# A GNN layer with residual and layer norm: more source columns gathered row by row, a part of the rows by ScalarE's queue

**Profile.** The page is one execution under the profiler, slowest core; times in us unless marked ns, Lnnn a source line. Parts: engine busy times, 40 slices in busy tenths (PEclk is TensorE's granted clock), DMA queues, the critical chain, the costliest instruction groups (busy, mean ns, idle before and its releaser), DMA issues. The chain is left out here.

```text
span 738.6 us, 17566 instructions
## 1 busy us (share of the span) xinstructions
PE 690.7 (94%) x4440; PEld 579.8 (79%) x4521; DVE 685.3 (93%) x1505; ACT 652.7 (88%) x1429; POOL 557.0 (75%) x590
## 2 busy tenths in 40 slices
PE   1999999999999999999999999999999999999940
PEld 1788888888888888888888888888888888888830
DVE  4799999999999999999999999999999999999960
ACT  1699999999999999999999999999999999999970
POOL 6777777777777777777777777777777777777776
PEclk9999999999999999999999999999999999999995
DMA  6755675766666655665675665575576566563422
GB/s 157 250 181 172 210 252 182 233 223 223 212 206 216 227 196 182 232 228 177 217 245 177 228 233 179 200 254 188 178 255 208 197 227 215 177 225 113 163 105 95
DMA packets 43030, 148.43 MB, mean 201 GB/s; under 512 B 15264, under 2 KB 17986, under 8 KB 30387
## 3 DMA queue, kind: packets, MB, share of 16 engines
q1 hardware_dynamic: 22289, 110.87, 41.1%
q0 software_dynamic: 18528, 36.42, 18.2%
q10 hardware_dynamic: 2112, 0.01, 0.2%
HBM read 84.71 MB, written 64.30 MB: 202 GB/s over the span
## 5 line engine op out<-in xcount | busy, mean ns | idle before, releaser
L588 ACT ACTIVATE node_z<-node_z,shift,scale 128x128 f32<-128x128 f32 x735 | 303.4, 489 | 0.0
L916 POOL DMA_INDIRECT out<-edge_z,out_t x196 | 191.6, 978 | 59.8 <-issue 58.6
L890 POOL DMA_INDIRECT dst_x<-in_x,dst_t x187 | 176.7, 945 | 57.0 <-issue 54.9
L890 POOL DMA_INDIRECT src_x<-in_x,src_t x180 | 171.4, 952 | 54.9 <-issue 51.5
L457 PEld LDWEIGHTS out_ps<-w_out,node_u 128*128 128x128 f32 x1568 | 206.7, 192 | 6.8 <-ACT node_u L570 0.7
L457 PE MATMUL out_ps<-w_out,node_u 128*128 128x128 f32 x1568 | 206.8, 275 | 4.1 <-ACT node_u L570 0.2
L694 DVE BATCH_NORM_STATS2 stats<-node_z 128x6 f32<-128x256 f32 x392 | 149.7, 424 | 1.8
L673 DVE TENSOR_TENSOR node_xT<-turned_ps,node_xT 128x512 fp32r<-128x512 f32 x196 | 134.4, 686 | 8.5 <-ACT node_xT L562 2.0
L570 ACT ACTIVATE node_u<-pre_ps,b_u 128x512 f32<-128x512 f32 x196 | 134.2, 685 | 3.1 <-PE pre_ps L425 2.9
L689 DVE TENSOR_TENSOR node_z<-out_ps,node_x 128x512 f32<-128x512 f32 x196 | 133.1, 679 | 1.7 <-PE out_ps L457 1.6
L562 ACT ACTIVATE node_xT<-turned_ps 128x512 fp32r<-128x512 f32 x196 | 115.1, 587 | 7.2 <-PE turned_ps L417 7.2
(11 more groups left out here) (95 smaller groups left out, 965.3 us busy)
## 6 DMA issues: line engine op xcount, KB each, us to landing
node_x<-in_x SPq DMA_DIRECT2D x49, 1024.0 KB
out<-node_z SPq DMA_DIRECT2D x48, 1024.0 KB, 4.1
src_x<-in_x SPq DMA_DIRECT2D x936, 0.5 KB
same<-goes_on SPq DMA_DIRECT2D x24, 256.0 KB
out<-edge_z,out_t POOLq DMA_INDIRECT x196
dst_x<-in_x,dst_t POOLq DMA_INDIRECT x187
src_x<-in_x,src_t POOLq DMA_INDIRECT x180
out<-node_z SPq DMA_DIRECT2D x1, 832.0 KB
```

What stands on the lines that cost most here:

```text
L588: scaled = act.activation(z, z, ACT.Identity, bias=shift[:, t % 2, b:b + 1], scale=scale[:, t % 2, b:b + 1])
L890: pool.indirect_dma_start(to[:, j, :], None, x[:, :], bass.IndirectOffsetOnAxis(ap=index[:, c + j:c + j + 1], axis=0)).then_inc(done, 16)
L916: pool.indirect_dma_start(out[:, :], bass.IndirectOffsetOnAxis(ap=index[:, j:j + 1], axis=0), rows[:, j, :], None, bounds_check=N - 1, oob ...
```

**Starting point.**

- time, median of 3 runs: 741.0 us (740.84 to 741.17)
- profiled execution: time, span: 740.23 us, 738.6 us
- PE, DVE, ACT, POOL busy: 94%, 93%, 88%, 75%
- GpSimd's idle time put down to "issue", before scatters, destination and source gathers: 58.6, 57.3, 53.4 us
- ScalarE's waits for VectorE's `edge_pre`, 49 times: 29.7 us
- ScalarE's waits for TensorE's `edge_ps`, 47 times: 14.1 us
- ScalarE's first four loads, issued at the start: time of an issue: 0.44 to 0.53 us

**Reference program.**

```python
edge_input = concatenate([x[src], x[dst]], axis=-1)
h = relu(edge_input @ msg_w1 + msg_b1)
message = h @ msg_w2 + msg_b2
messages = segment_sum(message, dst, num_segments=100000)
u = relu(concatenate([x, messages], axis=-1) @ upd_w1 + upd_b1)
y = x + u @ upd_w2 + upd_b2
out = (y - mean(y)) / sqrt(var(y) + 1e-5)        # over the 128 features of a row
```

**Change tried.** The row-by-row columns are now those of ten groups (8, 12, ..., 44) in place of seven, each spread over four steps. In each of these steps the sync engine issues 22 rows and ScalarE 10, 40 steps in all. ScalarE loads its 10 row numbers into registers at the start of the step, ahead of the edge relu, and issues one DMA after a block that it normalises: 4 in the run of five blocks, 3 in each run of four, none in the run of two. TensorE waits for both parts of the column. GpSimd gathers three columns fewer, since `by_row` follows the list.

```diff
-BY_ROW_STEPS = (24, 20, 24, 20, 20, 20)
-BY_ROW_LAST = 42
+BY_ROW_STEPS = (22, 22, 22, 22)
+BY_ACT_STEPS = (10, 10, 10, 10)
+
+BY_ACT_RUNS = (3, 0, 4, 3)
+BY_ROW_FIRST, BY_ROW_LAST = 8, 44
...
-    BY_ROW = [g for g in range(len(BY_ROW_STEPS), BY_ROW_LAST + 1, len(BY_ROW_STEPS))]
+    BY_ROW = [g for g in range(BY_ROW_FIRST, BY_ROW_LAST + 1, len(BY_ROW_STEPS))]
...
                         k = BY_ROW.index(t - 1)
-                        pe.wait_ge(src_by_row[k % 2], 16 * P * (k // 2 + 1))
+                        pe.wait_ge(src_by_row[k % 2], 16 * sum(BY_ROW_STEPS) * (k // 2 + 1))
+                        pe.wait_ge(src_by_act[k % 2], 16 * sum(BY_ACT_STEPS) * (k // 2 + 1))
...
-            def normalise(t, blocks, last=False):
+            def numbers_of(t):
+
+                for k, g in enumerate(BY_ROW):
+                    part = t - (g - len(BY_ACT_STEPS))
+                    if 0 <= part < len(BY_ACT_STEPS):
+                        if part == 0:
+
+                            act.wait_ge(turned, turn_place[g - AHEAD + 1, "src"] + 1)
+                        c, n = QUAD * g + QUAD - 1, BY_ACT_STEPS[part]
+                        first = sum(BY_ROW_STEPS) + sum(BY_ACT_STEPS[:part])
+                        _, index = nc.values_load_multi_w_load_instructions(
+                            list_rows[c % P:c % P + 1, c // P, SRC, first:first + n], engines=[mybir.EngineType.Activation],
+                            min_val=0, max_val=N - 1, skip_runtime_bounds_check_because="it is the number of a row of x")
+                        return [(src_x[first + p:first + p + 1, g % AHEAD, QUAD - 1, :], i, src_by_act[k % 2])
+                                for p, i in enumerate(index)]
+                return []
+
+            def gather_by_row(rows, n):
+                for _ in range(min(n, len(rows))):
+                    to, i, done = rows.pop(0)
+                    act.dma_start(to, x[bass.ds(i, 1), :]).then_inc(done, 16)
+
+            def normalise(t, run, rows=None, last=False):
                 act.wait_ge(shift_done, t + 1)
-                for b in blocks:
+                left = BY_ACT_RUNS[run]
+                for b in ACT_RUNS[run]:
                     z = block_of(t, b)
                     scaled = act.activation(z, z, ACT.Identity, bias=shift[:, t % 2, b:b + 1], scale=scale[:, t % 2, b:b + 1])
+                    if rows and left:
+
+                        gather_by_row(rows, 1)
+                        left -= 1
                 if last:
                     scaled.then_inc(act_normed, 1)
...
+                if t == 1:
+                    act.wait_ge(lists_in, 16 * 6)
+                rows = numbers_of(t)
                 if has_edges(t - 1):
                     edge_relu(t - 1)
...
                 if has_nodes(t - 2):
-                    normalise(t - 2, ACT_RUNS[2])
+                    normalise(t - 2, 2, rows)
...
                 if has_nodes(t - 2):
-                    normalise(t - 2, ACT_RUNS[3], last=True)
+                    normalise(t - 2, 3, rows, last=True)
...
                 if has_nodes(t - 1):
-                    normalise(t - 1, ACT_RUNS[0])
+                    normalise(t - 1, 0, rows)
...
                 if has_nodes(t - 1):
-                    normalise(t - 1, ACT_RUNS[1])
+                    normalise(t - 1, 1, rows)
```

More of the change, by code:

```diff
@@ L58, in gnn_resnorm @@
     REST_ROWS = E - P * (COLS - 1)
-    assert 0 < REST_ROWS <= 2 * BY_ROW_STEPS[1] and sum(BY_ROW_STEPS) == P
-    BY_ROW = [g for g in range(len(BY_ROW_STEPS), BY_ROW_LAST + 1, len(BY_ROW_STEPS))]
-    assert BY_ROW[-1] <= BY_ROW_LAST and BY_ROW_LAST + 4 < GROUPS - 1
+    assert 0 < REST_ROWS <= 2 * BY_ROW_STEPS[1] and sum(BY_ROW_STEPS) + sum(BY_ACT_STEPS) == P
+    assert len(BY_ACT_STEPS) == len(BY_ROW_STEPS)
+    BY_ROW = [g for g in range(BY_ROW_FIRST, BY_ROW_LAST + 1, len(BY_ROW_STEPS))]
+    assert BY_ROW_FIRST >= AHEAD and BY_ROW_LAST + 4 < GROUPS
     assert E % SPLIT == 0 and N < FAR
@@ L205, in gnn_resnorm @@
         scattered = sems("scattered", EDGE_RING)
-        src_by_row, rest_by_row = sems("src_by_row", 2), sem("rest_by_row")
+        src_by_row, src_by_act, rest_by_row = sems("src_by_row", 2), sems("src_by_act", 2), sem("rest_by_row")
         turned, turn_copied = sem("turned"), sem("turn_copied")
@@ L649, in step @@
                 if has_nodes(t - 1):
-                    normalise(t - 1, ACT_RUNS[1])
+                    normalise(t - 1, 1, rows)
+                assert not rows
             with nc.allow_non_contiguous_dma(reason="one edge in a partition"):
@@ L661, in _ @@
             edge_relu(GROUPS)
-            normalise(GROUPS - 1, ACT_RUNS[2])
-            normalise(GROUPS - 1, ACT_RUNS[3], last=True)
+            normalise(GROUPS - 1, 2)
+            normalise(GROUPS - 1, 3, last=True)
             deviation(GROUPS)
```

**Outcome.** New time over old: 1.043, so slower.

The changed kernel takes 772.46 us (median of 6 runs, 770.69 to 778.30) against 741.14 us (6 runs): a ratio of 1.043 (95% interval 1.041 to 1.045), 31 us slower.

What follows compares the result with a forecast made beforehand. The prediction took GpSimd's indirect DMAs and the computing engines with their last store to end almost together, GpSimd 2.6 us behind: 741.0 - 2.2 (three gathers fewer) + 0.2 (delay at ScalarE's copy) = 739.0 us, between 737.8 and 750.

Steps and rivals of the forecast that it cites:

- GpSimd and the computing engines end almost together: At the kernel's end: GpSimd's last eight scatters begin at 726.09 us, only 2.6 us behind the last store's landing at 723.50.
- the 3.8 us that three gathers save: On GpSimd: three gathers fewer, 3 x 1.27 us; at most 2.6 us reach the end, gain put at 2.2 us.
- an issue of a row by ScalarE fits under the block beside it: ScalarE's 400 row DMAs: 0.41 us a row against blocks about every 0.4 us; perhaps 0.05 us a row sticks out.
- the loading of the ten numbers: On ScalarE, each step with rows: falls into its 0.59 us wait for the edge sum; no duration of its own given.
- its 0.41 us a row: Sync engine's cost of a row, 8.11 / 20 us, used to judge whether ScalarE's issues fit under its blocks.
- The way to slower that it named: ScalarE's issues 0.1 us longer than a block, seven before the copy, 0.35 us in 40 steps: 753 us; slower overall 0.39.

**Why the prediction was wrong.**

The prediction was 739.0 us, a small gain; the kernel takes 772.46 us, 31 us more than before.

**The main cause** is a detail of the row numbers, not the row DMAs. In the change the sync engine loads 22 numbers from positions 0, 22, 44 and 66 of the list, ScalarE ten from 88, 98, 108 and 118. Loads of many numbers that begin off a multiple of four (16 bytes) are slow on both engines. The sync engine's 22 numbers took 4.66 to 4.82 us from 22 and 66, and 1.80 to 1.99 us from 0 and 44. ScalarE's ten took 2.34 to 2.46 us from 98 and 118 in the first steps, and 1.17 to 1.47 us from 88 and 108. With every load widened to begin and end at a multiple of four, and all the row DMAs kept, they took 1.60 to 1.79 us and 0.95 to 1.27 us, and the kernel took 740.34 us in place of 772.46.

**Each engine's loads are enough to slow the kernel.** With ScalarE's new work left out altogether the kernel still took 768.62 us: the sync engine's step, about 15 us against the 14.07 of the computing engines, used up the queue's lead in 14 steps; from then on stores came late, VectorE waited 28.0 us for them, and the steps averaged 15.1 us. With the sync engine's loads put right and ScalarE's left, the kernel took 812.99 us. In the changed kernel itself the first 14 steps, in which the sync engine isn't behind yet, average 14.54 us by ScalarE's loads, and the later ones 15.02 us, as with the sync engine's loads alone. So the two don't add up, and leaving out ScalarE's part alone brings back only 4 us.

**Step by step.**

- The prediction said that GpSimd and the computing engines end almost together, and that of the 3.8 us that three gathers save at most 2.6 us reach the end. The mechanism holds: with the loads put right, GpSimd stood 2.17 us before the last two groups' scatters, waiting for the last store:

```profile
721.61 0.97 POOL L955 DMA_INDIRECT out<-edge_z,out_t  x1 [0.30 <-issue]
724.76 0.98 POOL L955 DMA_INDIRECT out<-edge_z,out_t  x1 [2.17 <-DMA out<-node_z]
```

  The size was too large. I had put it at 2.2 us; the last scatter began at 733.71 in place of 735.03 us, 1.3 us earlier, and the medians differ by 0.6 us (740.34 and 740.95 on the same chip, a ratio of 0.998 to 1.000). The store landed 0.4 us later than before (719.93 + 3.96 = 723.89), and starting again took 0.9 us.
- It said that an issue of a row by ScalarE fits under the block beside it. Right. With one number loaded and ten rows issued a step, ScalarE's steps stayed at about 14.1 us until the sync engine fell behind. The rows go out about 0.4 us apart, and in the step looked at each begins 0.3 to 0.5 us ahead of the block that it stands behind in the program, so ScalarE's sequencer runs one or two instructions ahead of its blocks. The Trainium skill, in Advanced Engine Details and Errata, section Engine Queue Depths, gives ScalarE a queue of 8 instructions on Trainium2. The one or two seen here lie inside that; no run here tests the depth.
- It let the loading of the ten numbers fall into ScalarE's wait of 0.59 us for the edge sum, at no cost. This is the step that failed. The load sits in ScalarE's own stream right ahead of the edge relu. It begins 0.28 us before the copy ahead of it, the copy and the wait take 1.18 us, and the relu begins 0.10 us after the load's end, so a load of up to 0.28 + 1.18 - 0.10 = 1.36 us hides. From 98 and 118 the load took 2.34 us or more. With ten numbers from there and only one row issued, ScalarE still stood 1.58 us before the relu. From 88 and 108 it took 1.17 to 1.47 us at first, later up to 2.92. With twelve numbers on multiples of four it took 0.95 to 1.27 us and hid throughout.
- I had not taken a duration for the load from the kernel before, where the sync engine's loads of 20 and 24 numbers took 1.38 to 1.78 us. Reading it would not have warned me: all its loads begin at multiples of four, and twelve numbers loaded that way on ScalarE took 0.95 to 1.00 us in all but two steps, which hides.
- What was left out: the sync engine. The prediction used its 0.41 us a row and never added up its step. In the changed kernel that is about 10 us of rows, 3.4 us of gap on average (4.8 and 2.0), and 1.5 us of other issues, 14.9 us in all: more than a step. With starts at multiples of four the gap is 1.8 us and the step at most about 13.3 us.
- The way to slower that it named, issues 0.1 us longer than a block for 753 us, isn't what happened: with the loads put right and all 400 rows issued by ScalarE, the kernel is as fast as before. That 753 us lay on the right side is chance.

**What to carry to other kernels.**

Loading registers holds its engine, though it isn't counted as busy and the timeline leaves it out: ask for the tile that the numbers are read from, and the records of the loads and their lengths are there. Load row numbers in groups that begin at a multiple of four, padding the group where the split doesn't fit. And add up the step of every queue that a change touches, the sync engine's too; when leaving out a suspect brings the time back only a little, look in the trace for the next holder before acquitting it.

**What the runs showed of the hardware.**

- The start of a load of several numbers counts, by the same instruction and the same count: 22 numbers in 1.80 to 1.99 us from positions 0 and 44, and in 4.66 to 4.82 us from 22 and 66. The end counts less: 24 numbers between multiples of four took 1.60 to 1.79 us. ScalarE's loads agree: ten from 98 and 118 in 2.34 us or more, ten from 88 and 108 in 1.17 us or more, twelve between multiples of four in 0.95 us or more. Every slow start lies two numbers past a multiple of four; odd starts were not tried. Why the start matters isn't settled by these runs.
- A single number takes 0.45 to 0.47 us mostly, from 98 or 118 as from 88 or 108.
- ScalarE's load of ten numbers from 98 or 118 took 2.34 to 2.46 us in the first steps of the changed kernel, and 4.11 to 4.92 us where the sync engine's store of 1 MB was issued with the copy ahead of it or just before. Its loads of one number, and of ten from 88 or 108, were longer at times too (up to 2.25 and 2.92 us). That busy DMA engines are the reason is a reading of the traces and not isolated; twelve numbers between multiples of four had DMA engines that busy only once, and took 1.27 us then.
- A kernel can become slower when one of two holders is removed: 812.99 us with the sync engine's loads put right, against 772.46 us. The reading, not isolated, is that the prompt sync engine brought its large transfers under ScalarE's slow loads. About 11 us of it is TensorE's clock: it was granted half for 3.4 us in 12 steps, after it had waited for the late edge relu; these steps averaged 15.24 us and the other eight of their kind 14.29.
